# Attention over a graph on eight cores: the query product as three float32r products, and a joined step for the first bounds

### Which function is being tuned?

```python
def reference(x, adj, Wf, bf, Wg, bg, W, bW):
    f = x @ Wf + bf
    g = x @ Wg + bg
    e = relu(f @ g.T)
    scores = where(adj > 0, e, -9e15)
    attention = softmax(scores, axis=1)
    y = attention @ (x @ W + bW)
    return layernorm(x + y, axis=-1)
```

### What does the change do?

- f: the high parts of x and Wf are rounded by two ScalarE instructions a chunk in place of one, and the order of TensorE's products and of VectorE's work changes.
- q: the float32 product (16 matmuls of two passes) becomes 48 float32r products. ScalarE rounds WgT, GpSimd takes its rest, ScalarE writes f's high part from PSUM, and VectorE takes f's rest from PSUM.
- f times bg is written by ScalarE from PSUM, no longer by GpSimd. GpSimd keeps the sum over chunks, its second half behind the first pair of x.
- The first join now covers x's first two pieces together with the bounds of x's own rows, Wf, Wg and bf; the groups of pieces are (0,2), (2,4), (4,6), (6,10). The floor of a maximum is now part of a reduction.
- Later joins are laid at other places, the loads of WgT all come ahead of x, and there are 10 warm-up matmuls in place of 9.

The diff without the declarations of semaphores and column numbers:

```diff
@@ -52,20 +52,18 @@
     assert T * P < 2 ** 12
     XPIECES = [(0, 2), (2, 4), (4, 6), (6, 8), (8, 10), (10, 12), (12, 14), (14, 18), (18, 22), (22, T)]
-    XGROUPS = [(0, 1), (1, 3), (3, 6), (6, len(XPIECES))]
+    XGROUPS = [(0, 2), (2, 4), (4, 6), (6, len(XPIECES))]
     NX, NG = len(XPIECES), len(XGROUPS)
     ACT_PIECES = 8
     GROUP_PAIRS = [XPIECES[b - 1][1] // 2 for _, b in XGROUPS]
-    X_JOINS, Q_JOIN, W_JOIN = (0, 2, 3, 4), 1, 5
-    JOIN_WIDTH = (1, 4, 1, 1, 1, 1)
-    NJ = len(JOIN_WIDTH)
+    X_JOINS, W_JOIN, NJ = (0, 1, 2, 3), 4, 5
     ADJ_RING, SIGN_RING, V_RING, E_RING, SLOTS = 4, 3, 4, 6, 3
     END_GROUPS = (4, 2, 2)
     END_TILES = sum(END_GROUPS)
     START_TILES = 12
     TAIL_TILES = 4
-    WARM_UP = 9
+    WARM_UP = 10
     DENSE = (0.73105858, -1.37795275)
     HALVES = ((0, HQ), (HQ, NQ))
@@ -94,6 +92,8 @@
         with nc.sbuf_tensor("fq_r", [P, 2, KC - 1, NQ + D], F32R) as rounded:
             fq_r = rounded
+            with nc.sbuf_tensor("wg_r", [P, 2, KC, D], F32R) as rounded:
+                wg_r = rounded
         xs = sb("xs", [P, T, 2, D], F16)
         V = sb("V", [P, T, 2, D], F16)
...
@@ -141,13 +142,16 @@
         u_s = qs
         xq_r, Wf_r = fq_r[:, :, :, 0:NQ], fq_r[:, :, :, NQ:NQ + D]
         fq_hi32 = fq_r[:, 0, :, :].bitcast(F32)
+        wg_hi32, f_hi32 = (half[:, 0, :, :].bitcast(F32) for half in (wg_r, f_r))
         neg_bg = sb("neg_bg", [P, KC], F32)
+        bf_bg = sb("bf_bg", [P, KC], F32)
         X_STAT = 0
         XQ_STAT, WF_STAT, WG_STAT, W_STAT = (NX + i * KC for i in range(4))
         stats = sb("stats", [P, W_STAT + KC], F32)
-        peak = sb("peak", [P, NJ, 4], F32)
+        peak = sb("peak", [P, NJ, 5], F32)
         sc = sb("sc", [P, 32], F32)
+        floored = sb("floored", [P, 5, 2], F32)
         pad_bias = sb("pad_bias", [P, 1], F32)
         neg_half = sb("neg_half", [P, 1], F32)
         table_loaded = sb("table_loaded", [P, 1], F32)
...
@@ -234,7 +242,8 @@
             flat = ps[:, bank:bank + banks, :].rearrange("p b n -> p (b n)")
             return flat.rearrange("p (t n) -> p t n", n=512 if hi - lo == NQ else 256)[:, 0:n, 0:hi - lo]
-        JOIN_BANKS = (2, 3, 1, 1, slot_bank(5), slot_bank(FULL))
+        JOIN_PARTS = ([(0, 0, 1), (1, 1, 5)], [(1, 0, 1)], [(slot_bank(3), 0, 1)], [(slot_bank(5), 0, 1)],
+                      [(slot_bank(FULL), 0, 1)])
         U_FREE = [max(u for u in range(NU) if slot_bank(u) <= bank < slot_bank(u) + max(units[u][1] // 2, 1)) + 1
                   if bank not in M_BANK else NU for bank in U_BANKS]
@@ -303,12 +312,9 @@
                 sp.dma_start(v32[:, pair % V_RING, :, :], x_nat[pair, :, :, :]).then_inc(
                     v_in[pair % V_RING], 16)
-            load_wg(0)
-            load_wg(1)
-            load_x(0)
-            load_wg(2)
-            load_wg(3)
-            for n in range(1, 6):
+            for k in range(KC):
+                load_wg(k)
+            for n in range(6):
                 load_x(n)
             load_adj(0)
             load_x(6)
@@ -359,25 +365,29 @@
             nc.gpsimd.memset(neg_half[:, :], -0.5).then_inc(half_ready, 1)
             for k in range(1, KC):
-                pool.wait_ge(fq_hi, k)
+                pool.wait_ge(Wf_hi, k)
                 nc.gpsimd.tensor_tensor(Wf_r[:, 1, k - 1, :], Wf_s[:, k, :], fq_hi32[:, k - 1, NQ:NQ + D],
                                         ALU.subtract).then_inc(Wf_lo, 1)
+            for k in range(KC):
+                pool.wait_ge(f_in[k], 16)
             pool.wait_ge(nbg_ready, 1)
+            nc.gpsimd.tensor_tensor(bf_bg[:, :], bf_c, neg_bg[:, :], ALU.mult).then_inc(bf_bg_ready, 1)
             for k in range(KC):
-                pool.wait_ge(f_ready, k + 1)
-                nc.gpsimd.tensor_scalar(fbg[:, k, :], f32[:, k, :], neg_bg[:, k:k + 1], None,
-                                        ALU.mult).then_inc(fbg_parts, 1)
+                pool.wait_ge(wg_hi, k + 1)
+                nc.gpsimd.tensor_tensor(wg_r[:, 1, k, :], WgT_s[:, k, :], wg_hi32[:, k, :],
+                                        ALU.subtract).then_inc(wg_lo, 1)
             pool.wait_ge(fbg_parts, KC)
             nc.gpsimd.tensor_tensor(fbg[:, 0:2, :], fbg[:, 0:2, :], fbg[:, 2:4, :], ALU.add).then_inc(fbg_parts, 1)
-            pool.wait_ge(fbg_parts, KC + 1)
-            nc.gpsimd.tensor_tensor(fbg[:, 0, :], fbg[:, 0, :], fbg[:, 1, :], ALU.add).then_inc(fbg_ready, 1)
             for pair in range(NPAIR):
                 pool.wait_ge(xs_hi, pair + 1)
                 tiles = slice(2 * pair, 2 * pair + 2)
                 nc.gpsimd.tensor_tensor(xs[:, tiles, 1, :], x_all[:, tiles, :], xs[:, tiles, 0, :],
                                         ALU.subtract).then_inc(xs_lo, 1)
+                if pair == 0:
+                    pool.wait_ge(fbg_parts, KC + 1)
+                    nc.gpsimd.tensor_tensor(fbg[:, 0, :], fbg[:, 0, :], fbg[:, 1, :], ALU.add).then_inc(fbg_ready, 1)
             for pair in range(V_EARLY):
                 pool.wait_ge(v_hi, pair + 1)
                 tiles = slice(2 * pair, 2 * pair + 2)
@@ -472,22 +482,32 @@
             for k in range(1, KC):
                 act.wait_ge(f_in[k], 16)
-                nc.scalar.copy(fq_r[:, 0, k - 1, :], fq_s[:, k, 0:NQ + D]).then_inc(fq_hi, 1)
+                nc.scalar.copy(xq_r[:, 0, k - 1, :], xq_s[:, k, :]).then_inc(xq_hi, 1)
+                nc.scalar.copy(Wf_r[:, 0, k - 1, :], Wf_s[:, k, :]).then_inc(Wf_hi, 1)
+            act.wait_ge(f_in[0], 16)
+            nc.scalar.activation(neg_bg[:, :], bg_c, ACT.Copy, scale=-1.0).then_inc(nbg_ready, 1)
+            for k in range(KC):
+                act.wait_ge(wg_in[k], 16)
+                nc.scalar.copy(wg_r[:, 0, k, :], WgT_s[:, k, :]).then_inc(wg_hi, 1)
             for m in range(KC):
-                act.wait_ge(f_in[m], 16)
                 act.wait_ge(f_done, m + 1)
-                nc.scalar.activation(f32[:, m, :], ps[:, F_BANK + m, 0:NQ], ACT.Identity,
-                                     bias=bf_c[:, m:m + 1]).then_inc(f_ready, 1)
+                nc.scalar.activation(f_r[:, 0, m, :], ps[:, F_BANK + m, 0:NQ], ACT.Identity,
+                                     bias=bf_c[:, m:m + 1]).then_inc(f_hi, 1)
+            act.wait_ge(bf_bg_ready, 1)
+            for m in range(KC):
+                act.wait_ge(f_lo, m + 1)
+                nc.scalar.activation(fbg[:, m, :], ps[:, F_BANK + m, 0:NQ], ACT.Identity, bias=bf_bg[:, m:m + 1],
+                                     scale=neg_bg[:, m:m + 1]).then_inc(fbg_parts, 1)
             x_split(0)
             x_split(1)
             act.wait_ge(q_scaled, 1)
             for m in range(KC):
                 act.wait_ge(q_done, m + 1)
                 nc.scalar.activation(qs[:, 0, m, :], ps[:, Q_BANK + m, 0:NQ], ACT.Copy, scale=col(sQ)).then_inc(q_hi, 1)
-            x_split(2)
             act.wait_ge(nb_done, 1)
             nc.scalar.copy(nb[:, :], ps[:, NB_BANK, 0:NQ]).then_inc(nb_ready, 1)
             edge_sign(0)
+            x_split(2)
             x_split(3)
             edge_sign(1)
             x_bound(ACT_PIECES)
@@ -584,11 +604,10 @@
             def take_peak(n, dst):
                 dve.wait_ge(peak_laid, n + 1)
-                w = JOIN_WIDTH[n]
-                laid = ps[:, JOIN_BANKS[n], 0:w * P].rearrange("p (w k) -> p w k", w=w)
-                link(nc.vector.tensor_reduce(sc[:, dst:dst + w], laid, AX.X, ALU.max))
-                nc.vector.tensor_scalar(sc[:, dst:dst + w], sc[:, dst:dst + w], LEAST_MAX, None,
-                                        ALU.max).then_inc(peak_joined, 1)
+                for bank, a, b in JOIN_PARTS[n]:
+                    laid = ps[:, bank, 0:(b - a) * P].rearrange("p (w k) -> p w k", k=P)
+                    link(nc.vector.tensor_reduce(floored[:, a:b, 0], laid, AX.X, ALU.max))
+                nc.vector.tensor_reduce(sc[:, dst:dst + b], floored[:, 0:b, :], AX.X, ALU.max).then_inc(peak_joined, 1)
                 dve.wait_ge(peak_joined, n + 1)
             def x_max(n):
@@ -641,49 +660,47 @@
             for i, value in enumerate(DENSE):
                 nc.vector.memset(dense[:, :, i], value).then_inc(dense_ready, 1)
             nc.vector.memset(ones[:, :], 1.0).then_inc(ones_ready, 1)
+            link(nc.vector.memset(floored[:, :, 1], LEAST_MAX))
             dve.wait_ge(ident_ready, 1)
             nc.vector.tensor_scalar(pad_bias[:, :], ident[:, P - 1:P], PAD_BIAS, None, ALU.mult)
             for k in range(KC):
                 dve.wait_ge(f_in[k], 16)
+                if k:
+                    dve.wait_ge(xq_hi, k)
+                    nc.vector.tensor_tensor(xq_r[:, 1, k - 1, :], xq_s[:, k, :], fq_hi32[:, k - 1, 0:NQ],
+                                            ALU.subtract).then_inc(xq_lo, 1)
                 amax(stat(XQ_STAT + k), xq_s[:, k, :])
                 amax(stat(WF_STAT + k), Wf_s[:, k, :])
-                if k:
-                    dve.wait_ge(fq_hi, k)
```

(132 more changed lines are left out.)

### What does the profiler show before the change?

One profiled execution on the slowest core, in us unless ns is written; L12 is line 12 of the kernel. 1 busy time (PEld: TensorE's weight loads), 2 busy tenths in 40 slices (PEclk: granted clock), 3 DMA queues, 4 the chain that ended last, 5 costly groups with the idle time before them and its releaser, 6 DMA issues.

```text
span 158.3 us, 2755 instructions; the slowest of 8 cores (156.6 to 158.3 us)
## 1 busy us (share of the span) xinstructions
PE 150.7 (95%) x1041; PEld 106.2 (67%) x1041; DVE 135.6 (86%) x230; ACT 107.7 (68%) x128; POOL 71.4 (45%) x50
## 2 busy tenths in 40 slices
PE   7899999999999999999999999999999999999960
PEld 7559765555555555589999998899855555564430
DVE  1399998789989998889969999999999999972872
ACT  3042556959999999999949689989599593121042
POOL 1052599653335977787550553399000005700121
PEclk9999999999999999999999999999999999999998
DMA  4999999999999953424440859430030000000014
GB/s 85 275 296 301 329 325 343 295 322 337 309 335 319 312 167 110 125 94 130 135 137 0 203 134 333 148 109 28 0 115 22 0 0 0 0 4 0 0 66 149
DMA packets 8075, 25.30 MB, mean 160 GB/s; under 512 B 896, under 2 KB 1024, under 8 KB 7936
## 3 DMA queue, kind: packets, MB, share of 16 engines
q1 hardware_dynamic: 8016, 25.11, 50.3%
q10 hardware_dynamic: 48, 0.03, 0.1%
HBM read 24.29 MB, written 0.85 MB: 159 GB/s over the span
## 4 chain that ended last, share of the span: by engine, by line
PE 80%; DVE 10%; issue 4%; DMA 3%; POOLq 0%; POOL 0%
PE ps L997 11%; PE ps L998 11%; PE ps L1001 11%; PE ps L1034 9%; PE ps L1036 9%; PE ps L1035 9%; PE ps L971 7%; PE ps L1113 5%; PE ps L943 4%; DMA S<-fq 3%; PE ps L939 3%; DVE S L747 2%; DVE S L741 2%; DVE ps L714 1%; DVE ps L692 1%
## 5 line engine op out<-in xcount | busy, mean ns | idle before, releaser
L1034 PE MATMUL ps<-S,V 128*128 128x208 f16 (+1 forms) x152 | 43.3, 285 | 0.4 <-DVE S L747 0.4
L1036 PE MATMUL ps<-S,V 128*128 128x208 f16 (+1 forms) x152 | 43.2, 284 | 0.0
L1035 PE MATMUL ps<-S,V 128*128 128x208 f16 (+1 forms) x152 | 43.2, 284 | 0.0
L997 PE MATMUL ps<-qs,xs 128*128 128x416 f16 (+1 forms) x136 | 40.6, 298 | 0.0
L1001 PE MATMUL ps<-qs,xs 128*128 128x416 f16 (+1 forms) x136 | 40.6, 298 | 0.0
L998 PE MATMUL ps<-qs,xs 128*128 128x416 f16 (+1 forms) x136 | 40.6, 298 | 0.0
L379 POOL TENSOR_TENSOR xs<-V,xs 128x1024 f16<-128x1024 f32 x13 | 27.7, 2135 | 16.4 <-ACT xs L420 16.4
L384 POOL TENSOR_TENSOR V<-v,V 128x1024 f16<-128x1024 f32 x8 | 17.3, 2166 | 16.8 <-ACT V L438 16.8
L1034 PEld LDWEIGHTS ps<-S,V 128*128 128x128 f16 x152 | 14.9, 98 | 5.8 <-DVE S L747 1.5
L417 ACT ACTIVATE V<-V,sc 128x1024 f32<-128x1024 f32 x13 | 14.8, 1142 | 5.7 <-DVE sc L581 5.7
L1036 PEld LDWEIGHTS ps<-S,V 128*128 128x128 f16 x152 | 14.9, 98 | 4.4
(11 more groups left out here) (102 smaller groups left out, 248.9 us busy)
## 6 DMA issues: line engine op xcount, KB each, us to landing
v<-x_nat SPq DMA_DIRECT2D x13, 512.0 KB, 5.2
adj_t<-adjT SPq DMA_DIRECT2D x13, 416.0 KB, 8.2
V<-xT SPq DMA_DIRECT2D x7, 512.0 KB, 14.1
V<-xT SPq DMA_DIRECT2D x3, 1024.0 KB, 20.6
S<-fq SPq DMA_DIRECT2D x4, 465.0 KB, 6.9
S<-WgT SPq DMA_DIRECT2D x4, 256.0 KB, 10.3
W_n<-W SPq DMA_DIRECT2D x1, 1024.0 KB, 21.9
xs<-x_rows SPq DMA_DIRECT2D x3, 256.0 KB, 3.9
```

Of the source, the lines that this page charges most:

```text
L997: nc.tensor.matmul(dst[:, j, :], x_hi, q_high, start=(k == 0), stop=False)
L1034: nc.tensor.matmul(dst, x_hi, w_hi, start=(t == 0 and lo == 0), stop=False)
L1035: nc.tensor.matmul(dst, x_hi, w_lo, start=False, stop=False)
L1036: last = nc.tensor.matmul(dst, x_lo, w_hi, start=False, stop=(t == T - 1))
```

### What were the times without the change?

| | before |
| --- | --- |
| time, median of 3 (lowest to highest) | 160.68 us (160.33 to 161.73) |
| time of the profiled execution | 160.61 us |
| its span on the slowest core, core 7 | 158.3 us |
| spans of cores 0 to 7 | 158.3, 156.7, 157.7, 156.6, 158.2, 158.1, 156.6, 158.3 us |
| busy: PE, VectorE, ScalarE, GpSimd | 150.7, 135.6, 107.7, 71.4 us |
| chain that ended last: PE, VectorE, DMA | 80%, 10%, 3% |
| granted TensorE clock, mean of a core | 0.992 to 0.999 |

### What happened to the run time?

The edit cost 0.97% of the run time.

| | before | after |
| --- | --- | --- |
| undisturbed times, lowest and highest | 160.33, 161.73 us (4 runs) | 161.91, 162.16 us (2 runs) |
| ratio to before, 95% interval | | 1.0097 [1.0049, 1.0144] |
| span of the profiled slowest core | 158.3 us (cores 0, 7) | 160.4 us (core 6) |
| spans of all cores | 156.6 to 158.3 us | 159.0 to 160.4 us |
| busy: PE, VectorE, ScalarE, GpSimd | 150.7, 135.6, 107.7, 71.4 us (core 0) | 148.0, 135.1, 112.4, 71.4 us (core 6) |

Two of the four timed executions after the change, at 184 and 185 us, were disturbed by the chip and are left out.

What follows compares the result with a forecast made beforehand. TensorE, busy from the first scores to the end, was taken as the bound, so only an earlier start counts: some 0.2 us on core 7, up to 0.9 on core 0, less some taken back, gave 160.4 us, range 159.0 to 161.9.

Steps and rivals of the forecast that it cites:

- q's saving on TensorE: In q on TensorE, 32 passes taking 11.2 us become 48 float32r products taking 9.1 us: 2.1 us less.
- the saving is spent in waits: Joint transposes inside q wait for VectorE until about 21.7 us, TensorE arriving at about 21; q ends at about 27.7.
- The start of the scores: Moving it is the change's worth: core 7 gains some 0.2 us, core 0 up to 0.9, early-loaded cores may lose.
- VectorE's later order: Some gain taken back, without a size, for the second group's scale after q's rests and VectorE's fuller first units.
- the strongest way to the other side: VectorE falls behind in the first units; TensorE waits 2 us before units 2 to 6, which would make 162.7 us.

### Why was the prediction wrong?

The forecast was 160.4 us, a small gain, with a range to 161.9 us. The measured times were 161.91 and 162.16 us, 1.0% slower [0.5%, 1.4%]. The main cause is two losses behind the part that the change is about. TensorE waits 0.8 us in the score stage for a transpose whose input VectorE now delivers later, and one instruction fetch for GpSimd now falls on the last store and delays it by 0.6 to 1.3 us. With that transpose laid one tile of products later and GpSimd's stream lengthened by 24 idle memsets, the changed kernel measured 1.0002 [0.9978, 1.0027] of the kernel before.

- **q's saving on TensorE was right.** 32 passes of 0.35 us were to become 48 products of 0.19 us, 9.1 us in all. The trace shows 9.5 us for the 48, with weight loads of 188 ns each.
- **That the saving is spent in waits was right.** The bound that joins x's first two pieces with those of the weights was expected at 21.7 us and q's end at 27.7. On core 0 the transposes of this bound started at 21.35 us and TensorE had waited 1.61 us for them; the 28 products left ended at 27.3 us, and TensorE waited 0.92 us more for ScalarE. The wait for the bound was put at some 0.7 us and was larger, because TensorE got there sooner (19.7 us, not 21).
- **The start of the scores gained nothing, and where it agreed core by core this was luck.** Gains of 0.2 us on core 7 and up to 0.9 on core 0 were expected, and a loss on cores whose loads came early. In the one profiled execution of each kernel it was 0.4 and 0.9 us sooner, and on cores 1, 3 and 6 1.1 to 2.0 us later; the latest core started at 29.5 us, before at 29.6. But the start on one core scatters by up to 2.0 us between kernels that differ, up to there, by idle padding alone. Over four kernels with the old front the mean start is 28.5 us and the latest cores are at 29.0 to 29.7; over six with the new front 28.9 us and 29.5 to 30.1. So no gain is to be seen, and perhaps a small loss. With VectorE relieved of 2 us of reductions ahead of the bound (those of Wg over 64 of 512 columns) the scores started no sooner (28.1 to 29.1 us), since VectorE then waited up to 2.36 us for x's first piece. The path is that landing, then 4.6 us of VectorE's work.
- **The step that failed: VectorE's later order was named and not sized.** The prediction took back "some" for the second group's scale and VectorE's fuller first units, and kept 2 us of waits before units 2 to 6 as the strongest way to the other side. The waits came, at one place and at 1.0 us of score stage (1.3 on core 0). The bound of x's last group came at 47.49 us on core 7, where it had come at 46.21, although the scores had begun 0.4 us sooner. The traces show two things ahead of it, whose shares were not tested apart. The scale of the second group now follows q's rests. And the long reduction stands behind the second unit, so that VectorE first waits 0.38 and 0.84 us for TensorE with that work still undone. The trace of the kernel before had the margin: VectorE without a gap from 31 us to that bound at 46.2, and TensorE at the transpose 0.9 us after it was ready. Moving only this transpose brought the stage back to 56.6 us on all cores. In two kernels with idle VectorE memsets that differ by nothing else it took the time from 1.0113 to 1.0065 of the kernel before, 0.8 us, though their intervals overlap.
- **The step that was missing: the end.** The prediction held the rest of the kernel fixed and so put the change of the end at nothing. GpSimd's stream grew from 64 to 66 traced instructions, and an 8192-byte instruction packet moved beside the last store on ScalarE's queue. The store's landing went from 1.6 to 1.7 us to 2.2 to 2.9. Two idle memsets on GpSimd in the kernel before reproduced it: the store at 2.2 to 3.4 us on all cores, the time up by 0.5% [0.26%, 0.73%]. In the kernel before the packet had stood 1.0 us behind the last instruction, where it cost nothing; with the two memsets it was gone from there. Lengthening ScalarE's or VectorE's stream moved other packets and not this one. The Trainium skill says in "Runtime: NRT & Kernel Launch", section "Instruction fetch mechanics", that each engine's instructions are fetched by DMA in blocks while it runs and that the cost of crossing a block is mostly hidden. Here it was not hidden, since it fell among the kernel's last packets, for which nothing is left to do but wait.
- **How the two losses show in the time.** With the transpose alone moved the ratio was 1.0098, no lower than the 1.0097 of the changed kernel. In its profiled execution the slowest core had a store of 4.1 us; that this hid the gain is not tested. With the transpose moved, the kernel whose store was still hit (40 idle VectorE memsets) took 1.0065 [1.0042, 1.0088] and the one whose store was not (24 idle GpSimd memsets) 1.0002 [0.9978, 1.0027]: 1.0 us for the fetch. How long the packet and the store take together varies from run to run and core to core (15.8 to 17.8 us for the last stretch where the fetch is present, 15.3 to 15.4 where it is not), and the slowest core is the one that counts.

Still open: where exactly GpSimd's stream is cut, and why the packet beside the store took 0.3 to 2.5 us. Two edits of the changed kernel, 24 idle ScalarE instructions and the narrower bounds of Wg, took 1.016 of the kernel before, more than the changed kernel itself, and no trace shows why. Also not tried is another order of f's rests and the joined bound on VectorE, which might make the start sooner.

### What carries over to other kernels?

When a bottleneck engine gets shorter work, look for what its partner engines do later than before: size every wait at a fixed place in the engine's order by the margin that the trace shows (here 0.9 us at one transpose), and not only the stretch that is changed. And compare the landing time of the last store and the instruction packets around it in the two traces, those just behind the end too: here two instructions more on an engine far off the critical path brought such a fetch onto the kernel's last transfer, and 24 more took it away again. And do not read a gain of some tenths of a microsecond on one core from one execution, where idle padding moves the same start by up to 2 us.

### What did the runs show of the hardware?

- An instruction fetch can hold up a store. In the packet records of the changed kernel the store's 48 packets on each core come in a burst, with a gap of 0.12 to 0.75 us ahead of the last three; in the kernel before there is no gap above 0.04 us. The instruction packet took 0.58 to 1.19 us, and ended 0.18 us ahead of the store's last packet on all cores. The Trainium skill says in "DMA: Bandwidth & Descriptors", section "Queues, rings and completion order", that each DMA engine takes its queues in turn, packet by packet. Those three packets behind one long one agree with that. The length recorded for the fetch is not the whole of it: with the transpose alone moved, core 3 had a gap of 0.84 us and a packet of 0.31 us.
- The fetches that padding of ScalarE, VectorE or GpSimd moved were of 8192 bytes. Those on another queue, eight to a core, were of 16384; that they are TensorE's is likely, its stream being by far the longest, and not tested. The page "Runtime: NRT & Kernel Launch" of the Trainium skill, section "Instruction fetch mechanics", speaks of 16 KiB blocks for each engine; only the second kind agrees.
- On VectorE the floor of a joined maximum, one instruction over four columns, took 1.69 us on core 7 of the kernel before and 0.35 us on core 2; over one column it took 0.15 us. In that kernel and the three built on it by idle padding it took 0.35 to 1.91 us, and on 31 of the 32 cores it ended 0.02 to 0.03 us behind the end of an elementwise GpSimd instruction (mostly an add of 1.95 us). So it looks as if it could not end while GpSimd's ran, but no edit tested this. The reduction that now holds the floor, over five columns, took 0.17 us, though not beside GpSimd's add.
